# The next block's input turned and projected behind the output products, and ScalarE takes the first head's term

**Trace summary.** One profiled execution on the slowest core, in us unless ns is written; L12 is line 12 of the kernel. 1 busy time (PEld: TensorE's weight loads), 2 busy tenths in 40 slices (PEclk: granted clock), 3 DMA queues, 4 the chain that ended last, 5 costly groups with the idle time before them and its releaser, 6 DMA issues. The chain is left out here.

```text
span 2143.7 us, 34396 instructions
## 1 busy us (share of the span) xinstructions
PE 1932.8 (90%) x12224; PEld 1687.6 (79%) x12224; DVE 1372.3 (64%) x3427; ACT 979.5 (46%) x2000; POOL 701.9 (33%) x687
## 2 busy tenths in 40 slices
PE   6979798982379999999999999999999999999898
PEld 4748485761268988998899889889988988998788
DVE  6576666757666656665665666566566756665666
ACT  3314232421235555555555555555555555554444
POOL 1202020200662243333323432433353143335764
PEclk9989898996599999999999999999999999999999
DMA  7430300203522222124111211511121141111231
GB/s 275 164 118 1 118 1 30 89 20 118 196 101 77 63 82 66 43 69 136 51 47 54 71 43 54 151 53 43 53 77 47 56 141 56 50 44 44 60 111 48
DMA packets 123783, 167.25 MB, mean 78 GB/s; under 512 B 14416, under 2 KB 92512, under 8 KB 123104
## 3 DMA queue, kind: packets, MB, share of 16 engines
q1 hardware_dynamic: 110352, 131.34, 19.6%
q0 software_dynamic: 12448, 33.59, 4.5%
q10 hardware_dynamic: 816, 0.14, 0.1%
HBM read 100.01 MB, written 65.01 MB: 77 GB/s over the span
## 5 line engine op out<-in xcount | busy, mean ns | idle before, releaser
L1854 DVE TENSOR_TENSOR ptl<-score_banks,pth 128x512 fp32r<-128x512 f32 (+3 forms) x432 | 257.9, 622 | 245.1 <-ACT pth L1226 244.5
L1208 ACT ACTIVATE prob<-prob,negmax 128x128 f32<-128x128 f32 (+15 forms) x256 | 307.7, 1202 | 121.9 <-DVE prob L1809 121.6
L942 PE MATMUL bank<-pth,vh 128*128 128x256 f32 x1088 | 314.0, 289 | 22.0 <-DVE ptl L1854 22.0
L942 PE MATMUL bank<-pth,vl 128*128 128x256 f32 x1088 | 308.4, 283 | 0.0
L942 PE MATMUL bank<-ptl,vh 128*128 128x256 f32 x1088 | 308.1, 283 | 0.0
L889 PE MATMUL score_banks<-kh,qh 128*128 128x512 f32 (+3 forms) x640 | 273.2, 427 | 18.8 <-DVE prob L1809 9.8
L1809 DVE TENSOR_SCALAR_CACHE_REDUCE prob<-score_banks,negmax 128x512 f32<-128x512 f32 (+3 forms) x384 | 249.0, 649 | 48.7 <-PE score_banks L891 15.9
L1226 ACT ACTIVATE pth<-score_banks 128x512 fp32r<-128x512 f32 (+3 forms) x432 | 220.9, 543 | 124.7 <-PE score_banks L928 121.0
L1397 POOL DMA_DIRECT2D scratch_slot_y<-ym x128 | 71.0, 555 | 546.3 <-ACT ym L1256 535.6
L1854 DVE TENSOR_TENSOR ptl<-bank,pth 128x512 fp32r<-128x512 f32 (+3 forms) x208 | 119.6, 575 | 184.4 <-ACT pth L1226 184.3
L942 PEld LDWEIGHTS bank<-pth,vh 128*128 128x128 f32 x1088 | 205.8, 189 | 39.0 <-issue 29.4
(11 more groups left out here) (324 smaller groups left out, 3953.8 us busy)
## 6 DMA issues: line engine op xcount, KB each, us to landing
w1T<-in_L_ffn_gate_up_proj SPq DMA_DIRECT2D x128, 192.0 KB, 2.5
scratch_slot_x<-zero SPq DMA_DIRECT2D x64, 256.0 KB, 2.1
xr<-scratch_slot_x SPq DMA_DIRECT2D x128, 128.0 KB, 3.1
scratch_slot_y<-ym POOLq DMA_DIRECT2D x128, 128.0 KB, 2.9
w2T<-in_L_ffn_down_proj SPq DMA_DIRECT2D x128, 96.0 KB, 2.5
scratch_khi<-khi SPq DMA_DIRECT2D x4, 1024.0 KB, 4.3
scratch_klo<-klo SPq DMA_DIRECT2D x4, 1024.0 KB, 7.5
scratch_vhi<-vhi SPq DMA_DIRECT2D x4, 1024.0 KB, 5.9
```

The source lines that it names most:

```text
L942: last = nc.tensor.matmul(ps[OB][:, 0:HPP * P], v[:, b, :], pt[:, b].rearrange("p i q -> p (i q)"), start=(b == 0 and x == 0), stop=(b == ...
L1208: nc.scalar.activation(row, row, ACT.Exp, bias=negmax[:, w % 2:w % 2 + 1], scale=-1.0, accum_out=rowsum[:, t % 4, i:i + 1]).then_inc(p_rea ...
L1854: V.tensor_tensor(ptl[:, at, i, :], turn_bank(w, g)[:, 0:n * P].rearrange("p (b q) -> p b q", q=P), pth[:, at, i, :].bitcast(F32), ALU.sub ...
```

**Starting point.**

- median of 3 runs: 2152.91 us
- the profiled execution: its own time, and its span: 2145.47 us, 2143.7 us
- TensorE busy: 1932.8 us, 90%
- VectorE busy: 1372.3 us, 64%
- ScalarE busy: 979.5 us, 46%
- GpSimd busy: 701.9 us, 33%

**Task.**

```python
x = L0_attn_u
xn = _layernorm(x)
# _L0_attn_ref
zxbcdt = jnp.einsum('bld,ed->ble', u, in_proj_w)
z = zxbcdt[..., :D_INNER]
xBC = zxbcdt[..., D_INNER:D_INNER + CONV_DIM]
dt = zxbcdt[..., D_INNER + CONV_DIM:]
xBC = _causal_depthwise_conv(xBC, conv_w, conv_b)      # 4 taps, then silu
dt = jax.nn.softplus(dt + dt_bias[None, None, :])
y = _ssd(xh, dt, A, B, C, D_skip)                      # 4 heads, scan over chunks
y = y.reshape(b, l, D_INNER) * jax.nn.sigmoid(z)
rms = jnp.sqrt(jnp.mean(yg * yg, axis=-1, keepdims=True) + EPS)   # one for each head
yn = (yg / rms).reshape(b, l, D_INNER) * norm_w[None, None, :]
out = jnp.einsum('bld,ed->ble', yn, o_proj_w)
# _L0_ffn_ref: gate and up from quantised weights, silu(gate) * up, down
g = _silu(_L0_ffn_ref(xn, ...))
x = x + s * g
xn = _layernorm(x)
# layer 1: causal attention (16 heads, 4 of keys and values), and a router with
# 64 experts, 4 for each token; x = x + attention * silu(experts)
```

**Change tried.** The jobs of the banks are now one list over all blocks. In it the next block's turned input (2 jobs) and its first four projected tiles (x0 to x3) stand between this block's output products and its turned output. Other parts change with it:

- The next block's raw input is loaded into xn itself, one block ahead. VectorE takes its statistics after the first chunk of the scan, and GpSimd normalises it in place.
- ScalarE copies each turned bank twice (rounded to xnh, and whole to xf, in the memory of mt). GpSimd subtracts the two for the remainder xnl. Before, VectorE made it from the bank.
- TensorE makes all products of x0 to x3 that need only xnh, and then those with xnl.
- VectorE copies x0 to x3 out of their banks behind the normalisation of the output (before, in the next block, among the convolutions).
- The convolution waits for the key stores alone; zs and hT wait for the value stores as well. The order of acc and zs in memory is exchanged. The convolutions 1 and 2 now come after the softplus of dt.
- ScalarE scales the first head's term of each chunk out of the bank; VectorE adds the other three to it.

```diff
+        next_mv = sw("next_mv", [P, NC, 2])
+        next_rstd = sw("next_rstd", [P, NC])
+        xf = mt[:].rearrange("p v h i -> p (v h i)").rearrange("p (k t) -> p k t", t=BLK)
...
+        acc = sb("acc", [P, NCV, BLK], F32, early)
         zs = sb("zs", [P, NH, BLK], F32, early)
-        acc = sb("acc", [P, NCV, BLK], F32, early)
...
+        def taken_early(it):
+
+            return [(it, f"xnT{k}", "act" if it else "dve") for k in range(KD)] + [(it, f"x{m}", "dve") for m in range(NH)]
...
+            return [(it, *job) for job in jobs] + (taken_early(it + 1) if it + 1 < NPASS else []) + [(it, *job) for job in rest]
...
@@ sync
+            def load_next(it):
+                filled(sp, it - 1, f"xnT{KD - 1}")
+                sp.sem_inc(sp_passed, 1)
+                sp.dma_start(xn[:], a["L0_attn_u"][0, it * BLK:(it + 1) * BLK, :].rearrange("(c p) d -> p c d", p=P)).then_inc(next_loaded, 16)
+
+            load_next(1)
...
-                sp.wait_ge(kv_stored, (it + 1) * 96)
-                sp.sem_inc(pass_stored, 1)
...
@@ tensor
+            def project_early(it):
+
+                for m in range(NH):
+                    b = begin_at(it, f"x{m}")
+                    cols = slice(DIN + m * P, DIN + (m + 1) * P)
+                    for k in range(KD):
+                        pe.wait_ge(xnh_ready, it * KD + k + 1)
+                        nc.tensor.matmul(b[:, :], winh[:, k, cols], xnh[:, k, :], start=(k == 0), stop=False)
+                        nc.tensor.matmul(b[:, :], winl[:, k, cols], xnh[:, k, :], start=False, stop=False)
+                for m in range(NH):
+                    b = bank(it, f"x{m}")
+                    cols = slice(DIN + m * P, DIN + (m + 1) * P)
+                    for k in range(KD):
+                        if it:
+                            pe.wait_ge(next_rest, (it - 1) * KD + k + 1)
+                        else:
+                            emptied(pe, it, f"xnT{k}")
+                        last = nc.tensor.matmul(b[:, :], winh[:, k, cols], xnl[:, k, :], start=False, stop=(k == KD - 1))
+                    last.then_inc(psum_ready, 1)
...
-                for m in range(NCV):
-                    project_input(f"x{m}", winh, winl, slice(DIN + m * P, DIN + (m + 1) * P), P)
+                project_input(f"x{NH}", winh, winl, slice(DIN + NH * P, DIN + (NH + 1) * P), P)
...
+                if it + 1 < NPASS:
+                    turn_input(it + 1)
+                    project_early(it + 1)
 
                 for k in range(KD):
                     b = begin(f"xn1T{k}")
...
-                if it + 1 < NPASS:
-                    turn_input(it + 1, lambda name: emptied(pe, it, jobs.last_in_bank(name)))
...
@@ scalar
+            def input_kept(it):
+                for k in range(KD):
+                    nc.scalar.activation(xf[:, k, :], bank(it, f"xnT{k}"), ACT.Copy).then_inc(act_evac, 1)
...
-                act.wait_ge(pass_stored, it + 1)
+                if it:
+                    act.wait_ge(k_stored, 32 * it)
+                    act.wait_ge(v_stored, 32 * it)
...
+                if it + 1 < NPASS:
+                    act.wait_ge(next_var, it + 1)
+                    nc.scalar.activation(next_rstd[:], next_mv[:, :, 1], ACT.Sqrt).then_inc(next_root, 1)
...
+                act.wait_ge(scale_ready, it + 1)
+                for c in range(NC):
+                    filled(act, it, f"o{c}0")
+                    nc.scalar.activation(ot[:, c, :], bank(it, f"o{c}0")[:, 0:D], ACT.Copy, scale=rinv[:, c * NH:c * NH + 1]).then_inc(head_ready, 1)
+                if it + 1 < NPASS:
+                    input_turned(it + 1)
+                    input_kept(it + 1)
...
@@ gpsimd
+                if it + 1 < NPASS:
+                    pool.wait_ge(next_scale, it + 1)
+                    for c in range(NC):
+                        nc.gpsimd.tensor_scalar(xn[:, c, :], xn[:, c, :], next_mv[:, c, 0:1], next_rstd[:, c:c + 1], ALU.subtract, ALU.mult).then_inc(xn_ready, 1)
+                    for k in range(KD):
+                        emptied(pool, it + 1, f"xnT{k}")
+                        nc.gpsimd.tensor_tensor(xnl[:, k, :], xf[:, k, :], xnh[:, k, :].bitcast(F32), ALU.subtract).then_inc(next_rest, 1)
...
@@ vector
-                taps_input(0)
-                taps_input(1)
-
-                dve.wait_ge(pass_stored, it + 1)
-                for m in range(EARLY):
-                    convolve(m)
-                    taps_input(m + 2)
-                for m in range(EARLY + 2, NCV):
-                    taps_input(m)
+                if it == 0:
+                    for m in range(NH):
+                        taps_input(0, m)
+                if it:
+                    dve.wait_ge(k_ready, it * KVH)
+                taps_input(it, NH)
+
+                if it:
+                    dve.wait_ge(k_stored, 32 * it)
+                convolve(0)
...
+                for m in range(1, EARLY):
+                    convolve(m)
+                if it:
+                    dve.wait_ge(v_stored, 32 * it)
...
                     chunk_outputs(c)
+                    if c == 0 and it + 1 < NPASS:
+                        dve.wait_ge(next_loaded, (it + 1) * 16)
+                        next_variance()
...
-                    for h in range(NH):
+                    for h in range(1, NH):
                         for c in two:
-                            if h:
+                            if h == 1:
+                                dve.wait_ge(head_ready, it * NC + c + 1)
+                            else:
                                 wait_for_head(c, h - 1)
...
-                layernorm(x1, xn1, it * 3 + 3, xn1_ready)
+                layernorm(x1, xn1, it * 2 + 3, xn1_ready)
+                if it + 1 < NPASS:
+                    for m in range(NH):
+                        taps_input(it + 1, m)
...
-                if it + 1 < NPASS:
-                    dve.wait_ge(x_loaded, (it + 2) * 16)
-                    layernorm(xt, xn, (it + 1) * 3 + 1, xn_ready)
```

More of the change, by code:

```diff
@@ L59, in __init__, with place, rank, before @@
     def __init__(self, jobs):
[L60 to L74, removed]
+        self.names = [(it, n) for it, n, _ in jobs]
+        self.engine = {(it, n): e for it, n, e in jobs}
+        assert len(self.engine) == len(jobs)
+    def place(self, it, name):
+        return self.names.index((it, name)) + 1
+    def rank(self, it, name):
+        at = self.names.index((it, name))
+        return sum(self.engine[n] == self.engine[it, name] for n in self.names[: at + 1])
+    def before(self, it, name):
+        at = self.names.index((it, name))
         return self.names[at - BANKS] if at >= BANKS else None
-    def last_in_bank(self, name):
-        at = self.names.index(name)
-        return self.names[at + (self.total - 1 - at) // BANKS * BANKS]
 def shape_constants():
@@ L357, in build @@
         NFIRST, NLOADS, NVECTORS, NSMALL = 2, 4, 3, 5
[L360 to L378, removed]
@@ L379, in build, with block_jobs, before_scan @@
-        jobs = Jobs(order)
-        def bank(name):
-            return ps[(jobs.place(name) - 1) % BANKS]
+        def taken_early(it):
+            return [(it, f"xnT{k}", "act" if it else "dve") for k in range(KD)] + [(it, f"x{m}", "dve") for m in range(NH)]
+        def block_jobs(it):
+            jobs = [(f"x{NH}", "dve"), ("dt", "dve")]
+            jobs += [(f"z{m}", "act") for m in range(NH)]
+            for m in range(MH):
+                jobs += [(f"gate{m}", "act")] if m < MH - 1 else []
+                jobs += [(f"up{m}", "dve")]
+            def before_scan(c):
+                return [(f"seg{c}", "act"), (f"dec{c}", "act"), (f"score{c}", "dve"), (f"xtok{c}", "dve"), (f"btok{c}", "dve")]
+            jobs += before_scan(0)
+            for c in range(NC):
+                jobs += before_scan(c + 1) if c + 1 < NC else []
+                jobs += [(f"st{c}", "dve"), (f"y{c}", "dve"), (f"down{c}", "act")]
+                jobs += [(f"ss{c - 1}", "dve")] if c else []
+            jobs += [(f"ss{NC - 1}", "dve")]
+            jobs += [(f"o{c}{j}", "dve") for pair in range(0, NC, 2) for j in range(2) for c in (pair, pair + 1)]
+            rest = [(f"xn1T{k}", "act") for k in range(KD)]
+            rest += [(f"k{h}", "dve") for h in range(KVH)] + [(f"v{c}", "dve") for c in range(NC)] + [("route", "dve")]
+            return [(it, *job) for job in jobs] + (taken_early(it + 1) if it + 1 < NPASS else []) + [(it, *job) for job in rest]
@@ L384, in filled, with bank @@
+        jobs = Jobs(taken_early(0) + sum(map(block_jobs, range(NPASS)), []))
+        def bank(it, name):
+            return ps[(jobs.place(it, name) - 1) % BANKS]
         def filled(eng, it, name):
-            eng.wait_ge(psum_ready, it * jobs.total + jobs.place(name))
+            eng.wait_ge(psum_ready, jobs.place(it, name))
         def emptied(eng, it, name):
-            s = act_evac if jobs.engine[name] == "act" else dve_evac
```

(83 more changed lines are left out.)

54 lines of the change are left out of this document (24 added, 30 removed).

**Forecast.** VectorE was to become the limit: 9.3 us per seam, 28 for three, plus 3 for the first head's term and perhaps 1 per seam from clock, against extra statistics; about 32 us saved, giving 2121 us (2108 to 2137).

**Effect.** The edit saved 1.6% of the run time.

The changed kernel took 2116.4 us, the median of 4 runs (2112.31 to 2119.88); the kernel before beside it took 2153.3 us. The ratio is 0.9836, with a 95% interval of 0.9821 to 0.9852. The forecast was 2121 us. The profiled execution took 2114.86 us, with a span of 2113.0 us.

The account below looks back on a forecast made before the run.

Parts of the forecast that it names:

- the wait between the blocks: Last key remainder to the next first convolution on VectorE, three seams: forecast 22 us less.
- the first head's term: Each block's tail on VectorE: moving this to ScalarE saves about 0.8 us, 3 us for four blocks.
- the scan: Last convolution to head scales on VectorE, four blocks: forecast 2 us more, for the extra statistics.
- the copies: Convolution chain on VectorE: three bank copies of 0.69 us leave it, 2.0 us more gained per seam.
- the keys: Key projections on TensorE: less idle time means a higher granted clock, perhaps 1 us per seam.
- VectorE becomes the limit, not TensorE: First-layer seams: VectorE becomes the limit, so not the whole 14 us of TensorE standstill per seam comes back.
- The convolution begins 7.3 us earlier, at 142.7: First seam: waiting for key stores alone, landing 7.5 us after issue, starts it near 142.7 instead of 149.95.
- VectorE slowed beside GpSimd: Seam, among the ways to a slower kernel: it loses more than it gains, about 2160 us; chance of slower 0.02.

**Why the prediction was right, and which of its terms missed.**

The forecast was 2121 us (2108 to 2137) and the time 2116.4 us. The direction and the main mechanism held, two terms were wrong in sign or size, and one was missing. That the total came so near is in part luck: over the first layer, the wait between the blocks (18.0 us less, and not 22), the first head's term and the start gave 11 us less than forecast, and the scan, the copies and the keys gave 9.5 us more.

**The main cause.** Between blocks, the first convolution waits for the memory that it shares with the stored keys, and for the projected input. The change shortens both waits together. The convolution now waits for the key stores alone, and the next input is normalised on GpSimd during the output products, so that it can be turned and projected by the time those stores land. In the traces the stretch from the last key remainder to the first convolution fell from 46.5 to 28.5 us over three seams, 18.0 of the 30.4 us by which the first layer got shorter. Both halves are needed. Waiting for the value stores again, in the changed kernel, gave back 25 us (ratio to before 0.9952 instead of 0.9836). The split wait alone, in the kernel before, gave nothing (1.0009), as TensorE's projections set the scan's start. In the kernel before they were already the later: TensorE came to the last convolved tile 0.7, 2.6 and 0.7 us after it was ready, and with only the split wait 2.6, 2.3 and 2.6 us after. Putting the normalisation back on VectorE between keys and values cost 14 us (0.9939 against 0.9873), measured where TensorE turned and projected late.

**VectorE becomes the limit, not TensorE: right.** TensorE stood still for 7.92, 3.70 and 2.21 us at the first seam before. With its early work put back behind the router product, and all else of the change kept, the kernel took 2121.69 us, ratio 0.9873: the holes that give the change its name are worth 8 us of 35. The first convolution then began 10.5 us behind the last key remainder, against 10.16, 9.56 and 8.74 us with the change. Most of TensorE's filled time had been waited for anyway.

**The convolution begins 7.3 us earlier, at 142.7: right in sum, by luck.** It began at 142.06, as two misses cancelled. Of the 7.9 us, 5.3 lie in the wait behind the keys (15.47 to 10.16 us) and 2.6 in keys that were done earlier, which this term did not have. The store was taken too short: the forecast put 7.5 us between the last key remainder and the convolution, and they were 9.5 us apart. The store was issued 0.5 us after the remainder was made and took 8.9 us to land; at the other seams it took 8.3 and 7.5. The value stores are now issued 3.1 us behind it (5.9 before), but that alone does not slow it: in the kernel that turned and projected late they were also issued 3.1 us behind it, and it landed in 7.5 us at every seam. What did stays open.

**Three bank copies leave the convolutions, 2.0 us a seam: right.** The stretch from the first to the last convolution went from 19.4 to 17.6 us in every block, which is three copies at 0.60 us from the start of one to that of the convolution behind it. In the first block 2.4 us of it came back as a later start, since there the copies now stand ahead of the convolution.

**Less idle TensorE gives a higher clock for the keys, 1 us a seam: right, and somewhat more than that.** In the kernel before, the key and value projections behind the first hole ran at a granted clock of 0.83.
**The first head's term on ScalarE takes 0.8 us off each block: wrong.** From the head scales to the output's statistics, VectorE took 10.3 us with ScalarE's term and 10.25 us without it, each at a full clock and with no GpSimd work in the way. ScalarE must first load a table and take the gate's silu, so VectorE waits 2.55 us for the first term. What VectorE saves in four operations it has lost in that wait. Only where the output products ran at half clock did it gain 0.8 us (11.15 against 11.93). The whole stretch even grew by 1.8 us over four blocks, because of the next point: its two stalls are 4.2 us.

**VectorE slowed beside GpSimd, named as the way to a slower kernel: it is there, but small.** At two of three seams two products of VectorE with both operands in SBUF took 2.77 us instead of 0.75, as GpSimd's subtraction had started first. Timelines of GpSimd and VectorE of the changed kernel, second seam:

```profile
215.68 2.73 POOL L1406 TENSOR_TENSOR xnl<-mt,xnh 128x512 fp32r<-128x512 f32 x2 [3.66 <-ACT mt L1132]
```

```profile
212.23 0.75 DVE L1731 TENSOR_TENSOR lm<-lm,gg 128x256 f32<-128x256 f32 x2
...
215.92 2.77 DVE L1731 TENSOR_TENSOR lm<-lm,gg 128x256 f32<-128x256 f32 x2
```

At the first seam VectorE came first (108.58, against 109.18) and took 0.75 us, and GpSimd's two subtractions took 3.23 us, against 2.52 where VectorE left them alone. With the first head's term back on VectorE the collision came at all three seams, and the kernel took 2123.22 us (ratio 0.9881). With the subtraction then held until VectorE's sums were made, it took 2109.66 us, which is the fastest measured (0.9822, though its interval of 0.9804 to 0.9840 overlaps that of the change). The Trainium skill, "SBUF — State Buffer", section "SBUF: two separate sides", says that a VectorE operation with two SBUF inputs and a GpSimd operation that reads SBUF take one port pair as an exclusive lock, for the whole instruction, whichever starts first. The rows agree, in both orders.

**What was missing.** The scan stretch got 4.3 us shorter over four blocks, which no term had. Before, TensorE came to the scan late: the scan stretch took 48.0 us in the second and the fourth block, and 50.45 in the third, where the projections ran at a granted clock of 0.86. With the change it took 47.42 us in every block, as the projections are done earlier and a slow clock in them falls into a wait. In the second block they fell to half the clock near 161, and the scan was not later. That TensorE was the later is also why the split wait alone gave nothing.

**What to carry to other kernels.**

Where a stage waits for a buffer and for its input at once, shorten both or neither: here one wait alone gave nothing, and together they gave most of 35 us. A hole on the busiest engine is worth only what is not waited for elsewhere in the same time (8 us of 35). Work moved to GpSimd is to be placed so that VectorE makes no product of two SBUF operands beside it, for the stall counts nearly twice if TensorE's clock falls in the gap behind it (6.2 us of stalls went with 5.3 us in the next stretch).

**What the hardware showed that was not expected.**

- Holding GpSimd's subtraction, with the first head's term on VectorE, took away a VectorE stall of 2.1 us at each of three seams and shortened the first layer by 15.8 us: 6.2 are the stalls, and 5.3 came in the next stretch. Another 3.4 are output products at full clock at two seams. They ran ahead of the stall, and their clock differed between the blocks of the kernel before too, so this part isn't shown to be the stall's. At the first seam the next stretch shows how: the gap ahead of the output's turning fell from 3.01 us to none, and eight transposes behind it took 1.06 instead of 1.94 us.
- The same lock shows in the convolution, which has two SBUF operands, beside GpSimd's operand for the scan: three taps took 3.65 us instead of 2.32, in the kernel before (165.11) as in the changed one. Timelines of GpSimd and VectorE:

```profile
149.37 2.72 POOL L1385 TENSOR_TENSOR mt<-pack,dA 128x512 f32<-128x512 f32 x2 [32.07 <-DVE dA L1613]
```

```profile
149.79 3.65 DVE L1565 SCALAR_TENSOR_TENSOR acc<-raw,convw,acc 128x512 f32<-128x512 f32 x3
...
153.92 2.32 DVE L1565 SCALAR_TENSOR_TENSOR acc<-raw,convw,acc 128x512 f32<-128x512 f32 x3
```

  VectorE's sums that read one operand from PSUM kept their 0.4 us each beside GpSimd's normalisation, which ran for 4.85 us.
- TensorE's clock also fell without a gap. In the kernel with the late turning, products of 128x512 began every 0.23 us until 144.2. Then came dt's narrow ones (128x4), and from 147.9 to 152.6 the 128x512 ones began every 0.43 us, though TensorE had not stood still. The same narrow products were followed by 128x512 ones every 0.23 us in the kernel before (from 154.3), so they don't bring the fall by themselves; what does isn't shown.
